# Wide attention: PSUM banks shared anew, TensorE's step reordered, moves halved

### What is the reference?

```python
B, T, C = (4, 256, 128)            # shapes of the original set-up; here x is 128 x 64 x 128
HEADS, DIM_HEAD = 16, 64
q, k, v = split_heads(x @ Wq), split_heads(x @ Wk), split_heads(x @ Wv)
q, k = apply_rope(q), apply_rope(k)
sim = jnp.einsum('bid,bjd->bij', q, k) * scale
sim = jnp.where(causal[None], sim, -jnp.inf)
out = jnp.einsum('bij,bjd->bid', jax.nn.softmax(sim, axis=-1), v)
return out @ Wo + bo
# in the decoder: x = x + _L1_attn_ref(_layernorm(x), ...)
```

### What does the change do?

PSUM: scores and P lie in two banks, V in two of its own. The moves of a tile are four instead of eight for each of Q and K, and each writes every second partition. TensorE's step has a new order and new distances: scores two steps behind instead of three, V three instead of two, Q in the step of its x transpose, the output projection four behind. TensorE unrolls 12 steps ahead of its loop instead of 8. The steps of GpSimd, ScalarE and VectorE are reordered too.

```diff
@@ -1345,7 +1345,6 @@
 
     NT = k.tiles
     QUADS = H1 // 4
-    ROWS = D1 // 2
     scale = float(D1) ** -0.5
     with ExitStack() as c:
         def sb(n, shape, dt=F32):
@@ -1378,11 +1377,12 @@
         rest_st = sb("rest_st", [P, 2, GROUP, 6])
 
         ps_qk = ps("ps_qk", [P, 2, 512])
-        ps_svt = ps("ps_svt", [P, 4, 512])
+        ps_sp = ps("ps_sp", [P, 2, 512])
+        ps_v = ps("ps_v", [P, 2, 512])
         ps_o = ps("ps_o", [P, 2, GROUP, P])
-        scores_ps = ps_svt[:, :, 0:QUADS * SEQ]
-        v_ps = ps_svt[:, 0:2].rearrange("p b (n d) -> p b n d", d=D1)
-        pt_ps = ps_svt[:, 2:4].rearrange("p b (n t) -> p (b n) t", t=P)
+        scores_ps = ps_sp[:].rearrange("p a (b c) -> p b a c", b=2)
+        v_ps = ps_v[:].rearrange("p b (n d) -> p b n d", d=D1)
+        pt_ps = ps_sp[:].rearrange("p b (n t) -> p (b n) t", t=P)
 
         newton, from_halves = sem("newton"), sem("from_halves")
         near_sems, mid_sems, far_sems, last_sems = ([sem(f"{part}_{n}") for n in ("sums", "ready", "newton")]
@@ -1405,7 +1405,7 @@
         own_begun, own_made, own_ready = sem("own_begun"), sem("own_made"), sem("own_ready")
 
         LAST = 5
-        PIECES = 8
+        PIECES = 4
         NG = NT // GROUP
         BOUNDS = (1, 4, 6, 10, NG)
         ADDED = {4: 4, 5: 8, 6: 10, 7: 13, 8: 15, 9: 18, 10: 20, 11: 23, 12: 26, 13: 28, 14: 31, 15: 33}
@@ -1441,10 +1441,9 @@
                 sp.wait_ge(rotated[n], t + 1)
                 if t >= 2:
                     sp.wait_ge(s_made, t - 1)
-                for h in range(4):
+                for pair in range(2):
                     for half in range(2):
-                        to = h % 2 * D1 + half * ROWS
-                        sp.dma_start(whole[n][to:to + ROWS, t % 2, h // 2], rot[n][h * ROWS:(h + 1) * ROWS, t % 2, half])\
+                        sp.dma_start(whole[n][half:P:2, t % 2, pair], rot[n][pair * D1:(pair + 1) * D1, t % 2, half])\
                           .then_inc(moved[n][t % 2], 16)
 
             load_choices(sp, k, k.choice_bufs)
@@ -1489,9 +1488,9 @@
                 pool.tensor_tensor(chosen[:, 0], chosen[:, 0], chosen[:, 1], ALU.add).then_inc(paired, 1)
 
             def step(i, u):
-                for stage, behind in ((rotate(1), 2), (divide, 4), (add_bias, 5), (rotate(0), 1), (subtract_max, 3),
-                                      (own_product, 6)):
-                    if stage is subtract_max and isinstance(i, int):
+                for stage, behind in ((rotate(1), 2), (subtract_max, 3), (add_bias, 5), (own_product, 6), (rotate(0), 1),
+                                      (divide, 3)):
+                    if stage is own_product and isinstance(i, int):
                         for g in weighed_in(i):
                             pair_up(g)
                     if has(i - behind, NT):
@@ -1530,16 +1529,17 @@
 
             def project_v(i, t, v):
                 if late(t, 1):
-                    pe.wait_ge(s_taken, t)
+                    pe.wait_ge(v_ready, t)
                 for b in range(2):
                     for half in range(2):
-                        mm = pe.matmul(ps_svt[half * SEQ:(half + 1) * SEQ, b], xt[:, v, b * SEQ:(b + 1) * SEQ],
+                        mm = pe.matmul(ps_v[half * SEQ:(half + 1) * SEQ, b], xt[:, v, b * SEQ:(b + 1) * SEQ],
                                        k.l1_wv[:, half], start=True, stop=True)
                 mm.then_inc(v_made, 1)
 
             def scores(i, t, v):
                 pe.wait_ge(moved[0][v % 2], 16 * PIECES + 8 * PIECES * (t - v % 2))
-                pe.wait_ge(v_ready, t + 1)
+                if late(t, 1):
+                    pe.wait_ge(s_taken, t)
                 if late(t, 2):
                     pe.wait_ge(pt_ready, t - 1)
                 pe.wait_ge(moved[1][v % 2], 16 * PIECES + 8 * PIECES * (t - v % 2))
@@ -1549,7 +1549,7 @@
                         of = slice(h % 2 * D1, (h % 2 + 1) * D1)
                         for b in range(2):
                             rows = slice(b * SEQ, (b + 1) * SEQ)
-                            mm = pe.matmul(scores_ps[rows, h, j * SEQ:(j + 1) * SEQ], whole[0][of, v % 2, h // 2, j, rows],
+                            mm = pe.matmul(scores_ps[rows, h // 2, h % 2, j * SEQ:(j + 1) * SEQ], whole[0][of, v % 2, h // 2, j, rows],
                                            whole[1][of, v % 2, h // 2, j, rows], start=True, stop=True)
                 mm.then_inc(s_made, 1)
 
@@ -1564,6 +1564,7 @@
 
             def values(i, t, v):
                 pe.wait_ge(pt_ready, t + 1)
+                pe.wait_ge(v_ready, t + 1)
                 if late(t, 1):
                     pe.wait_ge(x_added, t)
                 if has(i, NT):
@@ -1587,12 +1588,12 @@
                 mm.then_inc(y_made, 1)
 
             def step(i, u):
-                for stage, behind in ((project(0), 1), (out_project, 5), (x_transpose, 0), (scores, 3), (project(1), 1),
-                                      (p_transpose, 4), (project_v, 2), (values, 4)):
+                for stage, behind in ((x_transpose, 0), (p_transpose, 4), (project(1), 1), (scores, 2), (project_v, 3),
+                                      (values, 4), (project(0), 0), (out_project, 4)):
                     if has(i - behind, NT):
                         stage(i, i - behind, (u - behind) % 4)
 
-            pipeline(pe, NT, step, LAST, 4, 8)
+            pipeline(pe, NT, step, LAST, 4, 12)
 
         @block.scalar
         def _(act):
@@ -1649,11 +1650,11 @@
                     act.wait_ge(far_sems[2], SCALED)
                 if isinstance(i, int) and i == GROUP * BOUNDS[3] - 1:
                     act.wait_ge(last_sems[2], SCALED)
-                for stage, behind in ((o_copy, 5), (v_copy, 3), (normalise, 0), (x_copy, 0), (p_copy, 4), (exponential, 3)):
-                    if stage is p_copy and isinstance(i, int):
+                for stage, behind in ((o_copy, 5), (normalise, 0), (x_copy, 0), (exponential, 3), (p_copy, 4), (v_copy, 3)):
+                    if stage is exponential and isinstance(i, int):
                         for g in weighed_in(i):
                             weigh(g)
-                    if stage is exponential and isinstance(i, int):
+                    if stage is v_copy and isinstance(i, int):
                         for g in loaded_in(i):
                             act.wait_ge(combined, g - k.choice_bufs)
                             load_choices(act, k, g)
@@ -1683,8 +1684,9 @@
                 dve.wait_ge(s_made, t + 1)
                 if late(t, 2):
                     dve.wait_ge(pt_made, t - 1)
-                dve.tensor_tensor(sd[:, v].rearrange("p (h j) s -> p h (j s)", h=4), scores_ps,
-                                  bc(later_keys[:].rearrange("p j s -> p (j s)"), 1, 4), ALU.add).then_inc(s_taken, 1)
+                dve.tensor_tensor(sd[:, v].rearrange("p (b a j) s -> p b a (j s)", b=2, a=2), scores_ps,
+                                  bc(bc(later_keys[:].rearrange("p j s -> p (j s)"), 1, 2), 1, 2), ALU.add)\
+                   .then_inc(s_taken, 1)
 
             def maximum(t, v):
                 dve.wait_ge(s_taken, t + 1)
@@ -1731,16 +1733,17 @@
                     if has(i - behind, NT):
                         stage(i - behind, (u - behind) % 2)
 
+                when(mask, 3)
+                when(maximum, 3)
                 when(rotate(0), 1)
                 if isinstance(i, int) and i in (1, 2):
                     combine(1 if i == 1 else 3)
                     near.sums(0 if i == 1 else 2)
                 when(residual, 5)
-                when(mask, 3)
-                when(maximum, 3)
                 if isinstance(i, int) and i == 2:
                     near.aggregate(1)
                     near.aggregate(2)
+                when(add_up, 3)
                 when(rotate(1), 1)
                 if isinstance(i, int) and i == 1:
                     combine(2)
@@ -1749,7 +1752,6 @@
                 if isinstance(i, int):
                     for g in summed_in(i):
                         combine(g)
-                when(add_up, 3)
                 when(own_sum, 6)
                 if isinstance(i, int):
                     for g in summed_in(i):
```

### Where does the old version spend its time?

How to read it: one execution, slowest core, us unless ns; L and a number is a source line. 1 busy time by engine, 2 the same in 40 slices (tenths; PEclk the granted TensorE clock), 3 DMA queues, 4 the chain that set the end, 5 groups by cost and what they waited for, 6 DMA issues and landing times. The chain is left out here.

```text
span 1807.5 us, 63371 instructions
## 1 busy us (share of the span) xinstructions
PE 1585.3 (88%) x24717; PEld 1341.7 (74%) x24719; DVE 1456.7 (81%) x3215; ACT 952.8 (53%) x2012; POOL 1407.7 (78%) x1270
## 2 busy tenths in 40 slices
PE   3999999999998364899999999999999579729886
PEld 2888888888878253787888888888888459729776
DVE  6999999999985833888889898888888475678775
ACT  3788888888873313345545444444443371136554
POOL 3888898988984544899999899888888427677776
PEclk9999999999998666999999999999999878959999
DMA  9000050000000413544544434344343137352222
GB/s 256 21 11 9 6 200 14 19 19 18 18 10 1 141 31 91 139 106 112 126 118 109 98 95 99 96 97 97 97 97 96 34 110 237 115 181 78 77 75 57
DMA packets 155078, 154.08 MB, mean 85 GB/s; under 512 B 37246, under 2 KB 106944, under 8 KB 154160
## 3 DMA queue, kind: packets, MB, share of 16 engines
q1 hardware_dynamic: 128912, 125.14, 25.6%
q0 software_dynamic: 6704, 15.61, 2.9%
q10 hardware_dynamic: 19312, 11.48, 2.3%
HBM read 58.77 MB, written 26.71 MB: 47 GB/s over the span
## 5 line engine op out<-in xcount | busy, mean ns | idle before, releaser
L1460 POOL TENSOR_TENSOR wa_rot<-wa_rot,wa_cross 128x1024 f32<-128x1024 f32 x128 | 306.8, 2397 | 42.9 <-DVE wa_cross L1678 41.7
L418 POOL TENSOR_TENSOR choice<-choice,sa_mx 128x1024 f32<-128x1024 f32 x128 | 245.3, 1916 | 66.6 <-DVE sa_mx L671 66.0
L1526 PE MATMUL wa_ps_qk<-wa_xt,l_w 128*128 128x128 f32 x2048 | 267.5, 285 | 16.2 <-DVE wa_cross L1678 13.6
L1526 PEld LDWEIGHTS wa_ps_qk<-wa_xt,l_w 128*128 128x128 f32 x2048 | 242.9, 195 | 28.9 <-DVE wa_cross L1678 11.9
L1675 DVE TENSOR_TENSOR wa_rot<-wa_ps_qk,cos 128x1024 f32<-128x1024 f32 x128 | 155.6, 1216 | 35.6 <-PE wa_ps_qk L1526 35.6
L1625 ACT COPY wa_pt<-wa_ps_svt 128x1024 f32<-128x1024 f32 x64 | 64.9, 1015 | 221.8 <-PE wa_ps_svt L1562 221.8
L671 DVE TENSOR_REDUCE sa_mx<-choice 128x16 f32<-128x1024 f32 x128 | 154.8, 1210 | 0.1
L1466 POOL TENSOR_TENSOR wa_sd<-wa_sd,wa_mx 128x1024 f32<-128x1024 f32 x64 | 121.8, 1903 | 33.7 <-DVE wa_mx L1691 33.3
L540 PE MATMUL sa_ps_st<-ident,choice 128*128 128x128 f32 x1024 | 135.5, 276 | 5.4 <-ACT choice L612 2.0
L551 PEld LDWEIGHTS sa_ps_o<-sa_vbd,sa_pt 128*64 128x64 f32 x4096 | 137.9, 139 | 1.6 <-issue 1.6
L618 ACT COPY sa_pt<-sa_ps_st 128x1024 f32<-128x1024 f32 x128 | 129.5, 1012 | 17.6 <-PE sa_ps_st L540 13.2
(11 more groups left out here) (317 smaller groups left out, 4094.9 us busy)
## 6 DMA issues: line engine op xcount, KB each, us to landing
wa_whole<-wa_rot SPq DMA_DIRECT2D x1024, 64.0 KB, 2.0
choice_dram<-sa_zero_rows SPq DMA_DIRECT2D x32, 256.0 KB, 3.2
choice<-choice_dram ACTq DMA_DIRECT2D x22, 256.0 KB, 4.0
x_res<-in_x_dram SPq DMA_DIRECT2D x16, 256.0 KB, 6.8
sa_ctx_t<-in_ctx_t_dram SPq DMA_DIRECT2D x64, 64.0 KB, 1.8
c_index<-in_index_dram SPq DMA_DIRECT2D x2, 2048.0 KB, 7.8
xn_dram<-choice SPq DMA_DIRECT2D x16, 256.0 KB, 3.1
cs_ctx_t<-in_ctx_t_dram SPq DMA_DIRECT2D x16, 256.0 KB, 2.9
```

Source lines behind the costliest of these rows:

```text
L418: pool.tensor_tensor(sd[:, v % 4], sd[:, v % 4], mx[:, v % 4].unsqueeze(2).to_broadcast([P, H0, SEQ]), ALU.subtract).then_inc(sub_ready, 1)
L1460: pool.tensor_tensor(rot[n][:, v % 2], rot[n][:, v % 2], cross[n][:], ALU.add)\
L1526: mm = pe.matmul(ps_qk[:, half, j * P:(j + 1) * P], weight[:, half, j], xt[:, v], start=True, stop=True)
```

### What were the times without the change?

| what | us |
|---|---|
| time, median of 3 runs | 1810.16 (1803.8 to 1811.57) |
| the profiled execution's own time | 1809.31 |
| its span in the profile | 1807.5 |
| TensorE matmuls busy | 1585.3 (88%) |
| VectorE busy | 1456.7 (81%) |
| GpSimd busy | 1407.7 (78%) |
| ScalarE busy | 952.8 (53%) |

### What was expected?

The prediction took TensorE to bound the stage; 4 us won back cancels 4 us for VectorE's sums, and late scores add 23 us: 1810 + 23 = 1833 us, 1806 to 1846 in 8 of 10 cases.

### Faster or slower?

Slower: a run takes 1.2% more time than it did.

| what | before | after |
|---|---|---|
| time, median of 4 runs each, us | 1808.68 (1803.8 to 1811.57) | 1830.36 (1825.48 to 1833.34) |
| the profiled execution, us | 1809.31 | 1833.34 |
| span in the profile, us | 1807.5 | 1831.5 |

The ratio of the times is 1.012 (95% interval 1.0101 to 1.0139): the change makes the kernel 21.7 us slower by the medians. The two profiled executions lie 24.0 us apart; the one of the kernel after is the slowest of its four.

What follows compares the result with a forecast made beforehand.

Steps and rivals of the forecast that it cites:

- the place of the eight scalings in ScalarE's order: On ScalarE, x copy 0.27, scalings 2.45, exponential 1.06 and P copy 1.01 us run in order, so scores start some 2 us late.
- TensorE bounds the stage and cannot make up a wait: In the changed stage TensorE is busy 98.37 to 99.71 of 100 us, so it has no slack for new waits.
- The size, eleven waits of 2.1 us, 23 us in all: On TensorE ahead of the scores, eleven groups scaled once the pipeline is full: 11 x 2.1 = 23 us lost.
- 4.8 us on ScalarE against 2.9 on TensorE: From x transpose to scores TensorE needs 2.9 us for P and K; ScalarE's operations through the P copy take 4.8 us.
- The mechanism, that the scores wait for the P copy because scores and P share two banks: TensorE's scores in a step wait until ScalarE has copied P out in that step; only the K projection lies between.
- VectorE's sums of a group of tiles: On VectorE, sums right ahead of mask, maximum and Q's rotation, which K waits for: 4 us allowed as loss.
- The idle time that the new order could win back: Idle TensorE time, 0.3 to 1.6 us per 100, some 4 us over the stage, perhaps a little at its ends.
- The halved moves: Counted with the new order and V's separate banks as winning back at most some 4 us of idle TensorE time.

### Why was the prediction right in its outcome and main cause, and wrong in parts of its account?

The forecast was 1833 us, the kernel took 1830.4. The main cause is the place of the eight scalings in ScalarE's order. They now run, for 2.44 us, between the x copy and the exponential, so that exponential and P copy (the copy of transposed P out of PSUM) come late, and TensorE, which must not write scores into P's banks before that copy, stands still for up to 2.03 us. With the scalings alone moved into ScalarE's idle time ahead of the x copy, the kernel took 1811.5 us instead of 1830.4, 1.0019 of the kernel before (1.0004 to 1.0034); TensorE's waits ahead of the scores between 760 and 1120 us fell from 19.3 us to 3.1.

- TensorE bounds the stage and cannot make up a wait: held. It is busy for 100 of 100 us where nothing is scaled any more, and a step with scalings lasts 12.69 us or more where one without a listed wait lasts 10.6 to 11.0.
- The size, eleven waits of 2.1 us, 23 us in all: the step that was mis-sized. The rows it was worked out from, 4.8 us on ScalarE against 2.9 on TensorE, give 1.9 us a wait and 21 us in all. Six of the eleven were 2.02 or 2.03 us, but in the five others K had already been held by VectorE (by 0.39 to 1.33 us) in the same step, and the scores waited only 0.45 to 1.38 us more: 17.9 us. The sum came out near all the same, by luck, because a term was missing. After five of the six long waits the granted clock fell to 0.50 for a while, and those steps lasted 71.6 us together where five of 12.69 us, without the fall, make 63.5: 8.1 us. 17.9 + 8.1 = 26.0 us is what the scalings' place costs TensorE in this execution. Moving them gave the middle of the stage (fifth Q to last K) 21.4 us back and not 26.0, since K then waited longer for VectorE (9.6 us instead of 5.2) and the scores for moves (2.9 instead of 1.3).
- The mechanism, that the scores wait for the P copy because scores and P share two banks: true, but not the whole. With P put into V's banks, at most 0.9 us of that wait was left, now ahead of V, and the kernel still took 1834.1 us. The late scalings reach TensorE on three ways: P copy and banks; the late exponential, for which VectorE waits ahead of its sums and so comes late to Q's rotation and K; and GpSimd, which waits to add the scaled pair and then hands the moves their data late. With the first two cut but the scalings 1 us later the kernel took 1851.4 us, and with GpSimd's addition put behind its divide as well 1814.1. What GpSimd's way costs with the scalings where the change has them was not tested alone.
- VectorE's sums of a group of tiles, now ahead of Q's rotation, 4 us allowed: in the kernel after, K's waits from 760 to 1120 us grew from 3.0 to 5.2 us. With the scalings out of the way they were 9.6 us, 6.6 more than before, so the cost is there, partly hidden by the other waits.
- The idle time that the new order could win back, 4 us and perhaps a little at the ends: wrong in kind. The old waits from 760 to 1120 us (3.7 us) were not won back; others took their place. But where nothing is scaled a step of TensorE lasts 10.69 or 10.78 us where it lasted 10.78 and each fourth time 10.99, which makes some 6 us over the middle's 59 steps; the end of the stage became 7.0 us shorter, 3.3 of them in the last two output projections, which took 3.79 and 3.60 us before (granted clock 0.50 from 1424 to 1428 us, 0.59 from 1433 to 1437) and take 2.05 us now; and the start became 4.9 us longer, where V had filled TensorE's wait for a rotation and TensorE now stands still for 3.03 us ahead of the first scores. These three are read from the traces and were not tested by runs of their own.
- The halved moves were booked as a small gain. They are a condition of the new order: with the moves alone put back to eight the kernel took 1909.5 us, and TensorE waited 66.4 us for moves ahead of the scores. SyncE's queue then has 12.7 us of 100 to spare against 54.0; the old order did with 7.3. That scores two steps behind instead of three leave the moves too little time fits this, but was not tested apart.

In the profiled executions the start of the stage (first to fifth Q), its middle and its end (from the last K) changed by 4.9 + 23.1 - 7.0 = 21.0 us; the middle's 23.1 is 26.0 for the scalings and some 3 for further waits on VectorE and moves, less some 6 for the shorter steps.

### What carries over to other kernels?

Work that is done only in some steps, such as these scalings, has to be placed anew whenever an engine's order changes: look in the timeline for the hole that it used to fill and for the one that the new order leaves, here 2.44 us ahead of the x copy for 2.44 us of scalings. When a late operation feeds several engines with fixed orders, list everyone that waits for its engine, since taking away the wait that the profile shows first may only bring the next one forward. When a change reorders stages or shortens the distance between them, look first whether the transfer between them is quick enough, as the moves had to be here.

### What was not expected of the hardware?

Single waits of 2.02 or 2.03 us in an otherwise full stretch of TensorE were followed in five cases of six by a granted clock of 0.50: it stood there from 864 to 867 us after the wait that ended at 862.33, while after the equal wait that ended at 1015.58 it stayed at 1.00. With the scalings between exponential and P copy, eleven such waits of 2.02 to 2.08 us were followed by a fall only six times. So the length of the wait alone does not decide it, and what the clock adds to such a wait, 8.1 us in the profiled execution, may be another sum in the next. The Trainium skill states in "TensorE: Matmul & The Clock Gate", Part 1, that this clock has two states, 1.2 and 2.4 GHz. These rows agree, with 0.50 and 1.00 and values between only where a window spans a change.

A move on SyncE's queue takes a similar slot for 64 KB, to 32 partitions, as for 128 KB, to 64. The data rate in 40 equal slices from 1220 to 1245 us, before:

```profile
GB/s 105 105 105 85 98 95 105 98 95 105 102 56 26 105 105 102 105 102 98 105 92 102 105 105 105 102 105 105 105 20 102 98 102 105 105 105 105 105 98 105
```

and after:

```profile
GB/s 200 59 0 0 115 193 213 197 121 0 0 0 0 0 151 203 213 193 79 0 0 95 207 203 187 148 0 0 0 0 0 105 203 210 197 125 0 0 46 190
```

At 105 GB/s a move of 64 KB takes about 0.62 us of the queue, and at some 205 GB/s one of 128 KB about 0.64 us (estimates from these two rows). The queue's waits of 7.3 and 54.0 us from 1220 to 1320 us leave 0.63 and 0.62 us for each move, by an estimate of the same kind. Sixteen moves fill 10 us of a step of 10.8 us, eight half of it.
